# Gated MLPs with hidden units on the partitions and four token tiles per pass, and a reordered retention

## What was changed

In the MLPs 128 hidden units of one gate or up block (64 of each in the sixth block) are the loaded operand, and the features of four token tiles (two of each sequence) stream, 512 columns. The hidden block then lies with its units on the partitions, as the down product wants it, and the transposes of it go. One loop is written out over 8 passes (four for each MLP) of 6 blocks; the gate uses the Silu function, the code scales are applied per partition in the gate and the product, the norm's weight of `mlp` in the split of the features, and the down scales are folded into the gate row. The weights are loaded in another layout, in eight pieces, with several transfers each. In retention the gates have two buffers per sequence in turn, `out_low` of the first sequence comes ahead of the moments, `cut.take_lo` comes behind the features, the weights of `mlp` are not scaled, and ScalarE takes the values of the second sequence behind the first high output half. Hunks are cut to their core; lines of the MLPs that go are mostly not repeated, as they stand in the kernel above:

```diff
@@ build
-        signals = {}
-        keep.pair("w_mlp", [KC, IG * 2 * IW])
-        keep.pair("w_mlp_down", [IG * 3, D])
+        keep.pair("w_mlp", [KC, 2 * INTER])
+        keep.pair("w_mlp_down", [HC, D])
         keep.add("r2", [B, J, D])
...
@@ class Cut
...
     def scale(self, v, t):
-        for i, (_, _, _, scaling) in enumerate(self.parts):
-            v.wait_ge(self.loaded[i], t * 16 + 16)
-            v.wait_ge(self.lo.sem, self.lo.before(t, i))
-            scaling(self.full[i], self.raw[i], t).then_inc(self.scaled.sem, 1)
+        v.wait_ge(self.lo.sem, t + 2)
+        v.wait_ge(self.loaded[t % 2], self.arrived_at(t))
+        self.nc.vector.tensor_scalar(self.view(self.full(t), t), self.view(self.raws[t % 2], t), ZERO_POINT, None,
+                                     ALU.subtract).then_inc(self.scaled.sem, 1)
     def take_hi(self, act, t):
-        for i, (_, _, w, _) in enumerate(self.parts):
-            act.wait_ge(self.scaled.sem, self.scaled.now(t, i))
-            self.nc.scalar.copy(self.piece(w[0], t), self.full[i][:]).then_inc(self.hi.sem, 1)
+        if self.codes:
+            act.wait_ge(self.scaled.sem, self.scaled.now(t))
+        else:
+            act.wait_ge(self.loaded[t % 2], self.arrived_at(t))
+        self.nc.scalar.copy(self.target(t)[0], self.view(self.full(t), t)).then_inc(self.hi.sem, 1)
     def take_lo(self, v, t):
-        for i, (_, _, w, _) in enumerate(self.parts):
-            v.wait_ge(self.hi.sem, self.hi.now(t, i))
-            self.nc.vector.tensor_tensor(self.piece(w[1], t), self.full[i][:], f32(self.piece(w[0], t)),
-                                         ALU.subtract).then_inc(self.lo.sem, 1)
...
@@ gated_mlp
+    Q = J // 2
+    N = 2 * B * P
+    ITEMS = Q * len(kinds)
+    G = ITEMS * HC
...
+    m.add("xn", [2 * B, D])
+    m.add("feat", [KC, N])
+    m.pair_slots(["f"], [KC, N], 2)
+    m.slots(["sil", "hid"], [N], 2)
+    m["h"] = [m.over("w_qkvg_" + x, "h_" + x, [HC, N], dt=F32R) for x in ("hi", "lo")]
+    m.slots(["tmp"], [2, D], B)
...
+    PIECES = (1, 4, 7, 9, 13, 15, 18, 20)
+    def kind(i): return kinds[i // Q]
+    def quad(i): return slice(2 * (i % Q), 2 * (i % Q) + 2)
+    def x_of(i, s): return keep["x"][:, s, quad(i), :]
+    def r2_of(i, s): return keep["r2"][:, s, quad(i), :]
+    def GU(g): return bank[2 * (g % 2)], bank[2 * (g % 2) + 1]
+    def Y(s): return bank[4 + s]
+    def XT(c): return bank[6 + c]
+    def whole(j): return (j + 1) * P <= INTER
+    half = slice(P // 2, P)
+    def hidden(j): return slice(0, P) if whole(j) else half
+    def rows_of(w, j, which): return w[:, 2 * P * j + which * P:2 * P * j + (which + 1) * P]
...
@@ gated_mlp, VectorE
...
+            def product(g):
+                i, j = divmod(g, HC)
+                part = hidden(j)
+                v.wait_ge(silu.sem, silu.now(g))
+                if g >= 2:
+                    v.wait_ge(h_hi.sem, h_hi.now(g - 2))
+                up = GU(g)[1 if whole(j) else 0][part, :]
+                hid, sil = m["hid"][g % 2][part, :], m["sil"][g % 2][part, :]
+                if kind(i) == "mlp":
+                    nc.vector.tensor_tensor(hid, sil, up, ALU.mult).then_inc(prod.sem, 1)
+                else:
+                    nc.vector.scalar_tensor_tensor(hid, up, m["s_in"][part, 1, j:j + 1], sil, ALU.mult, ALU.mult).then_inc(prod.sem, 1)
+            def hidden_low(g):
+                j = g % HC
+                part = hidden(j)
+                v.wait_ge(h_hi.sem, h_hi.now(g))
+                nc.vector.tensor_tensor(m["h"][1][part, j, :], m["hid"][g % 2][part, :], f32(m["h"][0][part, j, :]),
+                                        ALU.subtract).then_inc(h_lo.sem, 1)
...
+            def leave(i):
+                mlp, gates = kind(i) == "mlp", gates_of(i)
+                v.wait_ge(down.sem, down.now(i * HC + HC - 1))
+                for s in range(B):
+                    last = nc.vector.tensor_tensor(m["tmp"][s][:], two(Y(s)[:]), r2_of(i, s) if mlp else gates[s],
+                                                   ALU.add if mlp else ALU.mult)
+                    if s + 1 < B:
+                        last.then_inc(y_out.sem, 1)
+                last.then_inc(y_out.sem, 1)
+            def add_to_x(i):
+                mlp, gates = kind(i) == "mlp", gates_of(i)
+                v.wait_ge(y_out.sem, y_out.now(i, B - 1))
+                if mlp:
+                    for s in range(B):
+                        last = nc.vector.tensor_tensor(m["tmp"][s][:], m["tmp"][s][:], gates[s], ALU.mult)
+                    step(last)
+                for s in range(B):
+                    nc.vector.tensor_tensor(x_of(i, s), x_of(i, s), m["tmp"][s][:], ALU.add).then_inc(x_out.sem, 1)
+            cut.clear(v)
+            norm(0)
+            features_low(0)
+            for g in range(G):
+                i, j = divmod(g, HC)
+                if g == Q * HC:
+                    v.wait_ge(ready, READY)
+                product(g)
+                if j == 1 and i:
+                    leave(i - 1)
+                if j == 2 and i + 1 < ITEMS:
+                    norm(i + 1)
+                if j == 4 and i + 1 < ITEMS:
+                    features_low(i + 1)
+                hidden_low(g)
+                if j == 1 and i:
+                    add_to_x(i - 1)
+                if j == 2 and i == 1:
+                    v.wait_ge(ready, READY)
+                    step(nc.vector.tensor_tensor(m["ffn_gate"][:], gate_row[:, :, 1, :],
+                                                 m["s_down"][:].unsqueeze(1).to_broadcast([P, B, D]), ALU.mult))
+                if j == 0 and i + 1 < ITEMS and kind(i + 1) != "mlp":
+                    moments_of_x(i + 1)
+                if j == 3 and i + 1 < ITEMS and kind(i + 1) != "mlp":
+                    features(i + 1)
+                if g in PIECES:
+                    cut.scale(v, PIECES.index(g))
+                if g - 1 in PIECES:
+                    cut.take_lo(v, PIECES.index(g - 1))
+            leave(ITEMS - 1)
+            add_to_x(ITEMS - 1)
@@ gated_mlp, ScalarE
+            def square(i, s):
+                for d in range(2):
+                    last = nc.scalar.activation(m["xn"][:, 2 * s + d, :], r2_of(i, s)[:, d, :], ACT.Square,
+                                                accum_out=m["sumsq"][:, 2 * s + d:2 * s + d + 1])
+                if s == B - 1:
+                    last.then_inc(sumsq.sem, 1)
+            def features(i):
+                hi = m["f"][i % 2][0]
+                if kind(i) == "mlp":
+                    act.wait_ge(xT.sem, xT.now(i))
+                    for c in range(KC):
+                        last = nc.scalar.activation(hi[:, c, :], XT(c)[:], ACT.Identity, scale=keep["norm16"][:, 1, c:c + 1])
+                    last.then_inc(f_hi.sem, 1)
+                else:
+                    act.wait_ge(feat.sem, feat.now(i - Q))
+                    nc.scalar.copy(flat(hi[:]), flat(m["feat"][:])).then_inc(f_hi.sem, 1)
+            def gate(g):
+                i, j = divmod(g, HC)
+                act.wait_ge(gu.sem, gu.now(g))
+                if g >= 2:
+                    act.wait_ge(prod.sem, prod.now(g - 2))
+                src = slice(0, P) if whole(j) else slice(0, P // 2)
+                nc.scalar.activation(m["sil"][g % 2][hidden(j), :], GU(g)[0][src, :], ACT.Silu,
+                                     scale=1.0 if kind(i) == "mlp" else m["s_in"][src, 0, j:j + 1]).then_inc(silu.sem, 1)
+            def hidden_high(g):
+                i, j = divmod(g, HC)
+                act.wait_ge(prod.sem, prod.now(g))
+                if i:
+                    act.wait_ge(down.sem, down.now(g - HC))
+                nc.scalar.copy(m["h"][0][hidden(j), j, :], m["hid"][g % 2][hidden(j), :]).then_inc(h_hi.sem, 1)
+            for s in range(B):
+                square(0, s)
+            features(0)
+            for g in range(G):
+                i, j = divmod(g, HC)
+                if g == Q * HC:
+                    act.wait_ge(ready, READY)
+                gate(g)
+                hidden_high(g)
+                if i + 1 < Q and j == 0:
+                    for s in range(B):
+                        square(i + 1, s)
+                if j == 3 and i + 1 < ITEMS:
+                    features(i + 1)
+                if g in PIECES:
+                    cut.take_hi(act, PIECES.index(g))
@@ gated_mlp, TensorE
+            def turn(i):
+                pe.wait_ge(xn.sem, xn.now(i))
+                if i:
+                    pe.wait_ge(f_lo.sem, f_lo.now(i - 1))
                 for c in range(KC):
-                    last = nc.tensor.transpose(GATE(s)[:, c * P:(c + 1) * P], m["xn"][s][:, c * P:(c + 1) * P], keep["ident"][:])
+                    for n in range(2 * B):
+                        last = nc.tensor.transpose(XT(c)[:, n * P:(n + 1) * P], m["xn"][:, n, c * P:(c + 1) * P], keep["ident"][:])
                 last.then_inc(xT.sem, 1)
+            def gate_up(g):
```

(258 more changed lines are left out.)

165 lines of the change are left out of this document (35 added, 130 removed).

## The program it belongs to

```python
# L1 attention block, after retention:  o is 2 x 1024 x 8 x 64
o = rmsnorm(o, gnorm_w) * (g * sigmoid(g))
residual = o.reshape(B, T, 512) @ o_w + residual
h = rmsnorm(residual, mlp_norm_w)
gate, y = split(h @ gate_w, 2)                  # 256 -> 2 x 704
attn = residual + (silu(gate) * y) @ down_w     # 704 -> 256
x = x + ga * attn
# L1 feed-forward block
h = layernorm(x) * (1 + cb) + sb
W = lambda wq, s: (wq.astype(float32) - 128.0) * s[:, None]
hid = silu(h @ W(wq_gate, s_gate).T) * (h @ W(wq_up, s_up).T)
x = x + gb * (hid @ W(wq_down, s_down).T)
```

## Where the time went without the edit

| what | us |
|---|---|
| median of 3 runs | 705.59 |
| profiled execution, its own time | 706.16 |
| its span | 704.4 |
| TensorE busy in the span | 591.4 (84%) |
| VectorE busy | 445.7 (63%) |
| ScalarE busy | 270.6 (38%) |
| TensorE busy from 300 to 350 us (retention), granted clock 1.00 | 46.36 of 50 |
| VectorE's product `mlp_hid`, 128x352, mean of 64 | 0.520 |

### Its profile

One profiled execution on the slowest core, in us unless ns is written; L12 is line 12 of the kernel. 1 busy time (PEld: TensorE's weight loads), 2 busy tenths in 40 slices (PEclk: granted clock), 3 DMA queues, 4 the chain that ended last, 5 costly groups with the idle time before them and its releaser, 6 DMA issues. The chain is left out here.

```text
span 704.4 us, 12374 instructions
## 1 busy us (share of the span) xinstructions
PE 591.4 (84%) x3806; PEld 524.2 (74%) x3806; DVE 445.7 (63%) x1333; ACT 270.6 (38%) x701; POOL 270.5 (38%) x401
## 2 busy tenths in 40 slices
PE   3878987509899708888998998869999999999997
PEld 2566765407778606677887787759999999999997
DVE  4645776303334327788778877545888788667765
ACT  1443321004355404445454534323434334534451
POOL 2112255551973348678778664220110001000100
PEclk9988995558999957999999999978999999999999
DMA  9970012394345332122022101011001000000000
GB/s 260 212 226 27 2 45 75 108 270 146 101 156 177 107 113 81 32 77 68 20 67 77 31 17 47 1 44 37 16 16 32 16 16 1 16 19 26 15 15 30
DMA packets 45564, 50.04 MB, mean 71 GB/s; under 512 B 20625, under 2 KB 39441, under 8 KB 45393
## 3 DMA queue, kind: packets, MB, share of 16 engines
q1 hardware_dynamic: 36848, 31.02, 15.4%
q0 software_dynamic: 5904, 16.65, 7.2%
q10 hardware_dynamic: 2768, 1.83, 1.1%
HBM read 32.97 MB, written 16.52 MB: 70 GB/s over the span
## 5 line engine op out<-in xcount | busy, mean ns | idle before, releaser
L1364 ACT ACTIVATE mlp_th<-bank 128x352 f32<-128x352 f32 x64 | 29.8, 465 | 97.7 <-PE bank L108 97.7
L1287 DVE SCALAR_TENSOR_TENSOR mlp_silu<-mlp_th,bank 128x352 f32<-128x352 f32 x64 | 33.2, 519 | 27.2 <-ACT mlp_th L1364 27.0
L729 DVE SCALAR_TENSOR_TENSOR front_e_silu<-front_e_th,bank 128x96 f32<-128x96 f32 x47 | 11.9, 254 | 57.6 <-ACT front_e_th L854 57.6
L1057 PE MATMUL bank<-w_exp,front_e_f 128*128 x188 | 44.4, 362 | 0.5
L108 PE MATMUL bank<-w_mlp_hi,mlp_f_hi 128*128 128x352 f32 x128 | 44.4, 346 | 0.1
L108 PE MATMUL bank<-w_ffn_hi,mlp_f_hi 128*128 128x352 f32 x128 | 43.4, 339 | 0.9
L459 POOL DMA_DIRECT2D slot_out<-front_yout x47 | 25.7, 548 | 47.0 <-ACT front_yout L860 44.9
L1253 POOL TENSOR_TENSOR mlp_ve<-mlp_mv,ln_eps 128x1 f32<-128x1 f32 x16 | 3.1, 191 | 102.4 <-DVE mlp_mv L250 102.4
L108 PE MATMUL bank<-w_mlp_lo,mlp_f_hi 128*128 128x352 f32 x128 | 42.2, 330 | 0.0
L108 PE MATMUL bank<-w_mlp_hi,mlp_f_lo 128*128 128x352 f32 x128 | 42.1, 329 | 0.0
L108 PE MATMUL bank<-w_ffn_hi,mlp_f_lo 128*128 128x352 f32 x128 | 41.2, 322 | 0.0
(11 more groups left out here) (286 smaller groups left out, 1938.8 us busy)
## 6 DMA issues: line engine op xcount, KB each, us to landing
front_xin<-slot_in SPq DMA_DIRECT2D x47, 128.0 KB, 2.1
slot_out<-front_yout POOLq DMA_DIRECT2D x47, 128.0 KB, 2.2
ret_rope<-in_rope SPq DMA_DIRECT2D x8, 512.0 KB, 3.5
slot_in<-front_zeros SPq DMA_DIRECT2D x23, 128.0 KB, 4.6
x<-in_x SPq DMA_DIRECT2D x8, 256.0 KB, 8.4
out<-x SPq DMA_DIRECT2D x16, 128.0 KB, 1.7
w_exp<-in_w_gate SPq DMA_DIRECT2D x8, 192.0 KB, 3.9
w_exp<-in_w_up SPq DMA_DIRECT2D x8, 192.0 KB, 4.0
```

The costliest lines, as they stand in the source:

```text
L729: step(nc.vector.scalar_tensor_tensor(m["e_silu"][i % 2][:], m["e_th"][i % 2][:], 1.0, GU(i)[:, 0:FE], ALU.add, ALU.mult))
L1057: last = nc.tensor.matmul(GU(i)[:, 0:2 * FE], m["e_f"][i % 2][:, c, :], lay0["w_exp"][:, bass.ds(expert, 1), c * 2 * FE:(c + 1) * 2 * FE]. ...
L1287: step(nc.vector.scalar_tensor_tensor(m["silu"][s][:], m["th"][s][:], 1.0, gate_of(s, gr), ALU.add, ALU.mult))
L1364: nc.scalar.activation(m["th"][s][:], gate_of(s, gr), ACT.Tanh, scale=0.5).then_inc(th.sem, 1)
```

## Forecast, written ahead of the run

The prediction took TensorE to bound the kernel where the gated MLPs run, by the matmuls' issue times. Its terms, 25 - 5 + 3 = 23 us saved, gave 683 us, range 671 to 694 us.

## On the chip

New time over old: 0.9675, so faster.

The changed kernel takes 682.76 us, the median of 4 runs (682.07 to 683.62), against 705.39 us beside it: ratio 0.9675, 95% interval 0.9652 to 0.9698. The profiled execution has a span of 681.8 us, 22.6 us less than the 704.4 us of before.

What follows compares the result with a forecast made beforehand.

Steps and rivals of the forecast that it cites:

- The MLPs' products and turns: In the MLPs: 21 us of hidden-block transposes go and 8 blocks gain 0.45 us each, 25 us off TensorE.
- the turns: Transposes of the MLPs' hidden block: 64 groups of three, each holding TensorE's queue about 0.33 us, 21 us saved.
- the longer products: In the MLPs, per four token tiles: 66 products of 512 columns (14.9 us) replace 96 of 352 (15.4 us).
- The larger first and last block: At the MLPs' start and end: four-tile work before the first product and after the last grows, 5 us given back.
- Retention: In retention: second gate buffer and VectorE's lost weight scaling, held to 3 us gain as TensorE was already busy.
- a second gate buffer: In retention: removes ScalarE's 31.5 us of gate waits for the gated output; part of the 3 us gain.
- the scaling of weights that VectorE loses: In retention: VectorE no longer scales weights; part of the 3 us gain, with no size of its own.
- The path to the slower side: In the MLPs: ScalarE and VectorE chain exceeds TensorE's 4.1 us by 0.6 us in 48 blocks, 712 us; slower 0.04.

## Looking back

### Why the prediction was right, and which of its terms were not

The forecast was 683 us, and the kernel took 682.76 us. The main cause is the one it named: the MLPs are bound by TensorE's issue times, and the transposes of the hidden block are gone from its queue. With 192 idle transposes of the same size put back into the new loop, the kernel took 701.61 us: 18.9 of the 22.6 us came back, with TensorE busy all the time (110.00 of 110 us from 480 to 590 us). The forecast had 21 us for them from their starts in the timeline. The row of a group of four shows 0.36 us to the next product and 0.08 us lost at that one, which is 21 us for all, but 1.7 us of it filled a gap that the new loop has at the first features of `ffn`.

That the sum came out within 0.3 us is partly luck, as three of its terms were mis-sized in ways that cancel:

- **The MLPs' products and turns, 25 us expected, 23.0 us measured** (225.86 us from first to last product before, 202.84 us after). The forecast had 21 us for the turns, which are worth 18.6 us by the length of the MLPs, and 4 us for the longer products. Products of 512 columns were estimated at 0.226 us and start 0.229 us apart; for 66 of them that is 15.1 us beside 15.36 us for 96 of 352 columns, so four tiles gain about 0.25 us here and not 0.45, 2 us in all. What makes the other 2.4 us of the 23.0 no run parts, and it stays open.
- **The larger first and last block, 5 us expected, 7.9 us measured.** From the end of retention to the first product it takes 9.46 us, where it took 3.77 us: squares, norm, eight turns and two halves of four tiles now follow one another with nothing beneath them. The end takes 2.2 us more.
- **Retention, 3 us expected, 7.5 us measured, and in part by a change that the forecast did not count.** It named a second gate buffer (ScalarE waited 31.5 us for the gated output) and the scaling of weights that VectorE loses, and held both to 3 us, since TensorE was busy 46 us of each 50. But the missing 4 us could be had: TensorE is now busy 49.00 us of 50. The new order of work on VectorE and ScalarE was not in the sum. With the old order alone put back the changed kernel takes 687.46 us, 4.7 us more; its retention is 3.6 us longer between the first and last state products, and TensorE waits 6.0 us for the low output halves in place of 1.2 us. With one gate buffer in place of two it takes 684.66 us, 1.9 us more, and retention is 2.4 us longer: ScalarE's waits for the gated output are back at 31.2 us, but TensorE waits only 2.2 us more for the low output halves. In the changed kernel ScalarE waits instead 19.3 us for the values' product and 12.6 us for the turned output. With both undone retention is still shorter than before (167.5 us against 170.7 us). That run differs from the kernel before, in retention, by the weight path, which has another layout, other transfers and no scaling on VectorE; 3.2 us are put down to it by this one comparison. That the scaling makes them is not shown, as no run has the scaling alone, but TensorE's 3.7 us of waits for VectorE's residual sum are gone with it.

A step left out by luck was harmless: the forecast took the turns' issue time as a gain, and of what runs beneath them it asked only after the hidden block's chain of ScalarE and VectorE, not after the next tile's features. In the old loop it would have failed. Without its turns the kernel before took 697.2 us, 9 us less and not 21. Its MLPs became 12.2 us shorter, and TensorE stood still for the next tile's features 15 times, for 6.9 us in all; 2.9 us are lost ahead of retention in that trace, where the code is the same. With the features' turn moved to the bank that had come free, and VectorE's work for them put earlier, it took 688.27 us, and its MLPs were 17.1 us shorter than with the turns. The new loop has that built in: it makes the features of the next four tiles during the pass before, into two buffers and two banks of their own, so it got all of the gain but the 1.7 us at the first features of `ffn`. Against the old loop with its turns (225.86 us) the new one with as many transposes takes 221.4 us. So the rest of the new loop (longer streams, four tiles at a time, less work on VectorE) is worth about 4 us by itself; beside that it lets the gain of the turns through.

The path to the slower side, a chain of ScalarE and VectorE per hidden block longer than TensorE's 4.1 us (712 us), did not come up. TensorE is busy for 75.00 of 75 us and 95.00 of 95 us in two stretches of the new MLPs, and VectorE for 64% and 65%; the one gap in the loop is 1.7 us at the first features of `ffn`.

In Perfetto Trace Analysis, "Identifying the Most-Contended Engine", the Trainium skill says that matmul busy time is not a good measure of how close a kernel is to its roof, because pipelined instructions look smaller in the trace. The traces agree that the busy time does not tell: the kernel before (109.89 of 110 us), the new one (75.00 of 75) and the new one with idle transposes (110.00 of 110) all show TensorE full, while the first and the second differ by over 20 us. The distance between starts told them apart.

### What to carry to other kernels

On an engine whose queue has no gaps, work is priced by the distance between starts, and a transpose that is only there to turn a product for the next one is best avoided by choosing which operand stands still. Before such a gain is booked, look for what runs beneath the removed work: here the next tile's features did, and the old loop, which made them late, kept 12.2 of 18.6 us in its MLPs, and 9 us in the kernel's time. A long wait of an engine that is not the bottleneck says little of what its removal brings (31.5 us of ScalarE's waits, 2.4 us of retention); the short waits of the bottleneck, here 6.0 us for the low output halves, say more.

### What was not expected of the hardware

A transpose's row lasts long against what it costs: the turns of the normed tiles have a median of 273 ns in the rows, and four idle transposes hold the queue for 0.36 us, plus 0.08 us at the product behind them, which is 0.11 us each. In TensorE: Matmul & The Clock Gate, "Part 4: PE-mode transpose", the Trainium skill has about 275 ns for a 128x128 transpose within a kernel. The rows here, of f32 tiles, agree with that as the duration of one; what 192 of them cost the kernel, 18.9 us, is 0.098 us each.
